# Causal attention of layers 0 and 3: several heads share a slot of 32 rows, and VectorE spreads q with a selector

## The chip, the cores and the metric

The kernel runs on one core of one Trainium2 chip. Its time is the device time of one execution in microseconds (us), the median of several runs. Lines (L1298) are those of the kernel before, TensorE is PE in the profile, VectorE is DVE, ScalarE is ACT, GpSimd is POOL, and the queue that issues the loads is SP (SyncE).

## The reference

Four layers, each `x = x + layernorm(attn(layernorm(x)))` and then the same with a feed-forward part, on rows of 128 channels in sequences of 256. Two of the eight parts hold the code at hand. Both are causal softmax attention with 16 heads of 8 channels:

```python
# layer 0, the attention inside its second part (routed experts follow)
q, k, v = jnp.split(x @ c_attn_w, 3, axis=-1)          # 16 heads of 8
att = jnp.einsum('bhqd,bhkd->bhqk', q, k) / jnp.sqrt(hd)
att = softmax(where(causal, att, -inf)); y = att @ v; y = y @ c_proj_w
# layer 3
k, q, v = jnp.split(x @ W_kqv.T, 3, axis=-1)
score = q @ k^T / sqrt(128) + slope[head] * (key - query)   # then softmax and @ v
```

The operands are float32. There are 32 sequences.

## The kernel before

The whole stack is one program of eight stages that run one after the other; the rows of x stay in SBUF. `causal_attn_stage` (L918) is used twice: in layer 0 with `inner=True` (its tiles are named l0t, its own layernorm and an output projection are within) and in layer 3 with `alibi=True` (l3a: a bias linear in the distance comes in through extra rows of q and k).

Two sequences (lanes 0 and 1) make a turn, there are 16 turns: the first, a hardware loop over the middle 14, and the last. A turn has 8 units, `u` 0 to 7: `g = u % 4` is a group of four heads, `n = u // 4` the lane. In each unit TensorE writes the four heads' scores into `pS` in two pairs, `p` 0 and 1; head `r` of a group uses the 32 rows `32 * r` to `32 * r + 31` of `qT` and `kT`, of which 8 held its channels (10 with the bias rows) and the rest zeros. So that every head of every group lies at the start of such a slot, q and k were made by four products each, one per group, with weights `wq`, `wk` spread to [128, 4, 128].

Each engine's program is written out by hand. TensorE, per unit `u`:

- scores of unit `u + 1`, pair 0 (`scores`, L1217; waits for `prob_ready`, the exponentials of unit `u`, pair 0), transposes of the probabilities of unit `u`, pair 0 (`transposes`, L1268), the transposes of the output of unit `u - 2` back to rows (`back_to_rows`, L1240; waits for `unit_copied`, ScalarE's copy of that output), a lane step `(u, 0)`;
- scores of unit `u + 1`, pair 1, transposes of pair 1, probabilities times v for unit `u - 1` (`weigh`, L1247), the third transposes, a lane step `(u, 1)`.

A lane step is one piece of the work for a whole sequence and uses the single bank `pL`: x transposed (x), q or k of two groups (q, k), v, and in layer 0 the output transposed (o) and projected (y). The table `LANE` says which stands where, for lane 1 in the first four units and lane 0 of the next turn in the last four:

```python
LANE = {(0, 0): ("q", 1, 0), (0, 1): ("q", 1, 1), (1, 0): ("k", 1, 0), (1, 1): ("k", 1, 1), (2, 0): ("v", 1),
        (3, 1): ("x", 0), (4, 0): ("q", 0, 0), (4, 1): ("q", 0, 1), (5, 0): ("k", 0, 0), (5, 1): ("k", 0, 1),
        (6, 0): ("v", 0), (7, 1): ("x", 1)}
```

Lane 0 of the first turn is made ahead of the loop, in the order of `START`, each step after VectorE has emptied `pL`.

VectorE, per unit: maxima of pair 0 (`tops`, L1082: two reductions L1086 and L1087, then `floor` L1088), `outputs` of unit `u - 2` (L1095, L1097), the reading of lane step `(u, 0)` (`copy_qk` L1065, `copy_v` L1076, `add_out`), maxima of pair 1, then a third of the next rows' layernorm (`front`, or `finish` of the old ones), and at the start of the next unit the reading of `(u, 1)`. ScalarE, per unit: copy of the transposed probabilities, four exponentials (L1376) of pair 0 of unit `u + 1`, copy, exponentials of pair 1, `copy_unit` (L1390) of unit `u - 1`, copy. SP loads the weights at the start of a stage (`load`), and VectorE waits for all of them.

Of the kernel before, what the change touches and what calls it, by code (L numbers as in the profile page):

```python
# [11 lines left out]
P = 128  # L12
SEQ = 256
# [904 lines left out]
def causal_attn_stage(nc, core, W, name, scale, load, n_loads, alibi, inner):  # L918
# [4 lines left out]

    U = 2 * GROUPS
    LANES = 2
    with ExitStack() as ctx:
        S = Stage(nc, ctx, name, LANES, core)
        wq = S.sb("wq", [P, GROUPS, P])
        wk = S.sb("wk", [P, GROUPS, P])
        wv = S.sb("wv", [P, P])  # L930
        wo = S.sb("wo", [P, P])
        ln_w = S.sb("ln_w", [P, 1])
        mask = S.sb("mask", [P, P], BF16)
        ident16 = S.sb("ident16", [P, P], BF16)
# [26 lines left out]

        LANE = {(0, 0): ("q", 1, 0), (0, 1): ("q", 1, 1), (1, 0): ("k", 1, 0), (1, 1): ("k", 1, 1), (2, 0): ("v", 1),
                (3, 1): ("x", 0), (4, 0): ("q", 0, 0), (4, 1): ("q", 0, 1), (5, 0): ("k", 0, 0), (5, 1): ("k", 0, 1),
                (6, 0): ("v", 0), (7, 1): ("x", 1)}
        if inner:
            LANE.update({(2, 1): ("o", 1), (3, 0): ("y", 1), (6, 1): ("o", 0), (7, 0): ("y", 0)})
        START = [("x", 0), ("q", 0, 0), ("q", 0, 1), ("k", 0, 0), ("k", 0, 1), ("v", 0), ("x", 1)]
        BY_ACT = "xo"  # L970

        def uses_of_turn(first, last):
# [54 lines left out]
        with nc.Block() as block:  # L1027
            @block.sync
            def _(eng):
                load(eng, weights_in, dict(wq=wq, wk=wk, wv=wv, wo=wo, ln_w=ln_w, mask=mask, ident16=ident16,  # L1030
                                           q_bias=q_bias, k_bias=k_bias))
                eng.wait_ge(weights_in, 16 * n_loads)

            @block.vector
            def _(eng):
# [26 lines left out]
                                                    S.back_rstd[:, n, t:t + 1], ALU.subtract, ALU.mult)  # L1062
                        ins.then_inc(inner_xn, 1)

                def copy_qk(t, what, n, b):  # L1065
                    tag = (what, n, b)
                    eng.wait_ge(*in_psum(t, tag))
                    dst = (qT if what == "q" else kT)[n][:, 2 * b:2 * b + 2, :]
                    src = pL[:, :].rearrange("p (g s) -> p g s", g=2)
                    if alibi:  # L1070
                        bias = (q_bias if what == "q" else k_bias)[:, 2 * b:2 * b + 2, :]
                        eng.tensor_tensor(dst, src, bias, ALU.add).then_inc(dve_read, 1)
                    else:
# [131 lines left out]
            def _(eng):  # L1205
# [82 lines left out]
                def project(t, before, x_turn, what, n, b=None):  # L1288
                    eng.wait_ge(*read(x_turn, ("x", n)))
                    if what == "v":  # L1290
                        lane_free(t, before, ("v", n))
                        for k in range(TILES):
                            ins = eng.matmul(pL[:, k * P:(k + 1) * P], S.xT[n][:, k * P:(k + 1) * P], wv[:, :],
                                             start=True, stop=True)
                    else:
                        lane_free(t, before, (what, n, b))
                        for h in range(2):
                            ins = eng.matmul(pL[:, h * SEQ:(h + 1) * SEQ], (wq if what == "q" else wk)[:, 2 * b + h, :],  # L1298
                                             S.xT[n][:, :], start=True, stop=True)
                    ins.then_inc(lane_in_psum, 1)  # L1300

                def rows_out(t, before, owner, n, tag):
# [135 lines left out]


def routed_block_stage(nc, core, W):  # L1440

    def load(eng, done, sb):
        for n in ("wq", "wk", "wv", "wo"):
            dst = sb[n][:, :] if n in ("wv", "wo") else sb[n][:, :, :]
            eng.dma_start(dst, W[f"L0_ffn_{n}"]).then_inc(done, 16)
        eng.dma_start(sb["ln_w"][:, :], W["L0_ffn_ln1_w"]).then_inc(done, 16)
        eng.dma_start(sb["mask"][:, :], W["causal_mask"]).then_inc(done, 16)
        eng.dma_start(sb["ident16"][:, :], W["ident16"]).then_inc(done, 16)

# [1714 lines left out]
def layout(inputs):  # L3164
# [40 lines left out]
    def spread(m):  # L3205

        o = np.zeros((128, 4, 4, 32), np.float32)
        o[:, :, :, 0:8] = m.reshape(128, 4, 4, 8)
        return o.reshape(128, 4, 128)
# [100 lines left out]
```

## Time and profile before

| | |
|---|---|
| median of 3 runs | 9178.86 us (9171.59 to 9181.33) |
| the profiled execution | 9176.2 us, span 9174.6 us |
| mean granted TensorE clock | 0.947 |
| TensorE busy | 7958.6 us (87%) |
| TensorE weight loads | 5654.9 us (62%) |
| VectorE busy | 6597.6 us (72%) |
| ScalarE busy | 5608.4 us (61%) |
| GpSimd busy | 1519.0 us (17%) |
| score products of layer 0, first and last start | 1612.6 and 2389.6 us |
| score products of layer 3, first and last start | 8246.3 and 8998.2 us |

Shares are of the whole span and average over eight stages; times in the trace count from the start of the span. A timeline row has the start, the time from the first start to the last end of the merged instructions, the engine, the line, the operation, what it writes and reads, how many, and in brackets how long the engine had been idle and what ended that. A product in float32 appears as several matmul records.

### The profile page before, as it was taken

The page shows a single profiled execution, that of the slowest core. Times are in us where ns is not written, and L with a number is a line of the kernel's source. Part 1 is how long each engine was busy: PE and PEld are TensorE (multiplying, and loading weights), DVE is VectorE, ACT ScalarE, POOL GpSimd, SP SyncE. Part 2 cuts the span into 40 slices and gives each one's busy share as a digit, 9 for nine tenths or more (in the row PEclk, how much of TensorE's full clock was granted, in tenths as well). Part 3 has the DMA queues.
Part 4 walks back from the last instruction along what each step waited for, and adds up shares of the span by engine and source line. Part 5 has one row for each costly group of instructions (what it writes and reads, how often), then busy time and mean ns, then how long its engine had stood idle before and what let it go on. Part 6 is the DMA issues. An engine that isn't in the chain of part 4 may idle for free. (4 is left out here: it accounts for less than half of the span.)

```text
span 9174.6 us, 154706 instructions
## 1 busy us (share of the span) xinstructions
PE 7958.6 (87%) x54586; PEld 5654.9 (62%) x54586; DVE 6597.6 (72%) x13012; ACT 5608.4 (61%) x9939; POOL 1519.0 (17%) x1289
## 2 busy tenths in 40 slices
PE   6778786999898888888879999588888888889998
PEld 5666665677675444444557776466665666657666
DVE  7999998677565999999942333777765666567776
ACT  6777776777544888888834443255553555427775
POOL 0000000000121001001001111244431334310002
PEclk9888988999999999999989999799999999989999
DMA  1000000000000122222220000000000000000000
GB/s 32 0 0 0 0 0 3 1 0 0 10 0 17 72 80 75 75 75 80 85 71 0 0 0 2 7 1 0 0 4 7 0 0 0 4 8 1 0 0 21
DMA packets 54628, 167.32 MB, mean 18 GB/s; under 512 B 8074, under 2 KB 31200, under 8 KB 37728
## 3 DMA queue, kind: packets, MB, share of 16 engines
q1 hardware_dynamic: 54496, 165.56, 5.0%
q8 instruction: 82, 1.34, 0.1%
q14 instruction: 50, 0.41, 0.0%
HBM read 157.13 MB, written 8.42 MB: 18 GB/s over the span
## 5 line engine op out<-in xcount | busy, mean ns | idle before, releaser
L1973 ACT ACTIVATE l1a_bond<-l1a_bond,l1a_pos 128x512 f32<-128x512 f32 x1024 | 656.0, 719 | 140.3 <-DVE l1a_bond L1704 139.3
L857 ACT ACTIVATE l1f_hT<-l1f_pH,l1f_b 128x512 f32<-128x512 f32 x512 | 351.9, 687 | 503.8 <-PE l1f_pH L776 495.5
L395 DVE TENSOR_TENSOR_SCAN l0a_state<-l0a_decay,l0a_drive 128x1024 f32<-128x1024 f32 x256 | 584.1, 2282 | 34.0 <-ACT l0a_decay L581 34.0
L1704 DVE TENSOR_TENSOR l1a_bond<-l1a_a_bond,l1a_b_bond_in 128x2048 f32<-128x2048 f32 x256 | 584.8, 2284 | 22.6 <-DVE l1a_prod L1665 12.5
L2480 POOL TENSOR_TENSOR l2t_inv<-l2t_n,minus_half 128x16 f32<-128x16 f32 x128 | 419.9, 3281 | 1041.5 <-DVE l2t_n L2385 1041.3
L711 DVE SCALAR_TENSOR_TENSOR l1f_r<-l1f_pY,l1f_gates,l1f_r 128x128 f32<-128x128 f32 x512 | 144.1, 344 | 623.0 <-PE l1f_pY L784 623.0
L1708 DVE TENSOR_TENSOR l1a_dmg<-l1a_a_dmg,l1a_b_dmg 128x2048 f32<-128x2048 f32 x256 | 584.8, 2284 | 0.0
L1792 PEld LDWEIGHTS l1a_p<-l1a_prod,ident 128*128 128x128 f32 x4096 | 471.5, 193 | 166.5 <-DVE l1a_prod L1665 131.8
L494 PE MATMUL l0a_pY<-l0a_prod,ident 128*128 128x256 f32 x2048 | 564.4, 425 | 1.1 <-DVE l0a_prod L400 1.1
L1792 PE MATMUL l1a_p<-l1a_prod,ident 128*128 128x128 f32 x4096 | 489.3, 278 | 76.0 <-DVE l1a_prod L1665 71.6
L575 ACT ACTIVATE l0a_dta<-l0a_dt,l0a_floor,l0a_a_neg 128x255 f32<-128x255 f32 x1024 | 528.4, 591 | 3.6 <-DVEq L352 3.6
L784 PEld LDWEIGHTS l1f_pY<-l1f_w,l1f_hT 128*128 128x128 f32 x4096 | 473.8, 192 | 39.6 <-issue 39.2
L1977 ACT ACTIVATE l1a_dmg<-l1a_dmg 128x2048 f32<-128x2048 f32 x256 | 487.6, 1905 | 0.0
L784 PE MATMUL l1f_pY<-l1f_w,l1f_hT 128*128 128x128 f32 x4096 | 479.1, 275 | 0.0
L494 PEld LDWEIGHTS l0a_pY<-l0a_prod,ident 128*128 128x128 f32 x2048 | 426.4, 219 | 64.8 <-DVE l0a_prod L400 1.5
L776 PE MATMUL l1f_pH<-l1f_xT,l1f_w 128*128 128x512 f32 x1024 | 461.9, 596 | 0.0
L2580 PE MATMUL l2t_pO<-l2t_v,l2t_probT 128*128 128x65 f32 (+1 forms) x3072 | 393.8, 273 | 1.6
L1376 ACT ACTIVATE l0t_prob<-l0t_pS,l0t_floor 128x128 f32<-128x128 f32 (+1 forms) x1024 | 347.3, 422 | 78.1 <-DVE l0t_floor L1088 77.9
L1376 ACT ACTIVATE l3a_prob<-l3a_pS,l3a_floor 128x128 f32<-128x128 f32 (+1 forms) x1024 | 347.3, 422 | 68.5 <-DVE l3a_floor L1088 68.1
L2580 PEld LDWEIGHTS l2t_pO<-l2t_v,l2t_probT 128*128 128x128 f32 (+1 forms) x3072 | 372.0, 190 | 23.3 <-issue 14.6
L1882 PE MATMUL l1a_pBond<-l1a_bond,l1a_w_bond 128*32 128x512 f32 x2048 | 287.5, 635 | 103.3 <-ACT l1a_bond L1973 97.5
L2383 DVE TENSOR_REDUCE l2t_n<-l2t_sq 128x16 f32<-128x1024 f32 x128 | 155.4, 1214 | 292.7 <-ACT l2t_sq L2679 292.7
(475 smaller groups left out, 19525.8 us busy)
## 6 DMA issues: line engine op xcount, KB each, us to landing
l1a_window<-val_rows SPq DMA_DIRECT2D x128, 1024.0 KB, 4.6
val_rows<-l1a_val SPq DMA_DIRECT2D x32, 128.0 KB, 1.9
out<-rows SPq DMA_DIRECT2D x1, 4096.0 KB, 15.9
l1f_w<-L_ffn_W SPq DMA_DIRECT2D x1, 2048.0 KB
l2t_wqkv<-L_ffn_wqkv SPq DMA_DIRECT2D x2, 768.0 KB, 4.5
l0a_w_conv<-L_attn_conv_w SPq DMA_DIRECT2D x1, 1024.0 KB, 5.0
l0a_pick<-bc_pick SPq DMA_DIRECT2D x1, 1024.0 KB, 6.9
l0f_w<-L_ffn_w SPq DMA_DIRECT2D x1, 1024.0 KB, 6.9
```

Source lines behind the costliest of these rows:

```text
L395: chain.link(eng.tensor_tensor_scan(out=state[k][:, :, :].rearrange("p g s -> p (g s)"), data0=decay[k][:, :, :].rearrange("p g s -> p (g ...
L494: ins = eng.matmul(pY[:, half, :], core.ident[:, :], prod[w % 2][:, g, :], start=(s == 0), stop=(s == STATES - 1))
L575: ins = eng.activation(dta[k][:, g, 1:SEQ], dt[n][:, half, 1:SEQ], ACT.Relu, bias=floor[:, 0:1], scale=a_neg[:, half, first + g:first + g ...
L776: eng.matmul(pH[k % 4][:, :], w1[:, e, c * P:(c + 1) * P], S.xT[0][:, :], start=True, stop=True).then_inc(h_in_psum, 1)
L784: ins = eng.matmul(pY[e % 2][:, t * P:(t + 1) * P], hT[e % 2][:, c, t * P:(t + 1) * P], w2[:, e * FC + c, :], start=(c == 0), stop=(c == F ...
L1376: ins = eng.activation(prob[u % 2][:, r, lo:hi], pS[:, r, lo:hi], ACT.Exp, bias=floor[u % 2][:, a, r:r + 1], scale=scale)
L1704: eng.tensor_tensor(bond[b % RING][:, :, :, :], windows_of(a_bond, b), b_bond_in[:, half, :, :].unsqueeze(1).to_broadcast([P, BATCH, SEQS, ...
L1708: eng.tensor_tensor(dmg[b % RING][:, :, :, :], windows_of(a_dmg, b), b_dmg[:, half, :, :].unsqueeze(1).to_broadcast([P, BATCH, SEQS, SEQ]) ...
L1792: ins = eng.matmul(p4[:, t * P:(t + 1) * P], core.ident[:, :], prod[k][:, j, :], start=(k == 0 and j == 0), stop=(k == 1 and j == RUN - 1))
L1973: ins = eng.activation(bond[b % RING][:, j, :, :], bond[b % RING][:, j, :, :], ACT.Gelu, bias=pos[:, k:k + 1])
L1977: eng.activation(dmg[b % RING][:], dmg[b % RING][:], ACT.Gelu).then_inc(dmg_act, 1)
L2580: ins = eng.matmul(pO[:, g, hh * (D + 1):(hh + 1) * (D + 1)], probT[u % 2][lo:P, b, r * P:(r + 1) * P], v[n][lo:P, kb, 4 * g + hh, :], sta ...
```

## The change

In layer 0 the weights of q and k are packed so that all 16 heads come out of one product each: slot `r` of 32 rows holds head `r` of the four groups, 8 rows each. k is stored as it comes, once for all groups (`kT` is [128, 1, 256]). For q, VectorE writes four copies, each multiplied with a column of `sel`, which is 1 in the 8 rows of its group and 0 elsewhere. The score product of a group runs over the same 32 rows as before; the other groups' rows of k meet zeros in q. A lane step of q and k together has one product each.

In layer 3 two groups share a slot (8 + 8 rows, and 2 + 2 rows for the bias), so q and k take two products each, in one step each, and VectorE makes q by four operations `q * sel + q_bias`.

`sel` is a new load in both stages, issued first. `wq`, `wk`, `kT` and `k_bias` get smaller, the scaling of `wq` and `wk` by the layernorm weight with them.

```diff
+    PACKS = 2 if alibi else 1
+    IN_PACK = GROUPS // PACKS
-        wq = S.sb("wq", [P, GROUPS, P])
-        wk = S.sb("wk", [P, GROUPS, P])
+        wq = S.sb("wq", [P, PACKS, P])
+        wk = S.sb("wk", [P, PACKS, P])
+        sel = S.sb("sel", [P, GROUPS])
-        k_bias = S.sb("k_bias", [P, GROUPS, SEQ]) if alibi else None
+        k_bias = S.sb("k_bias", [P, PACKS, SEQ]) if alibi else None
-        kT = [S.sb(f"kT{n}", [P, GROUPS, SEQ]) for n in range(LANES)]
+        kT = [S.sb(f"kT{n}", [P, PACKS, SEQ]) for n in range(LANES)]
...
         if inner:
-            LANE.update({(2, 1): ("o", 1), (3, 0): ("y", 1), (6, 1): ("o", 0), (7, 0): ("y", 0)})
-        START = [("x", 0), ("q", 0, 0), ("q", 0, 1), ("k", 0, 0), ("k", 0, 1), ("v", 0), ("x", 1)]
+            LANE = {(0, 0): ("q", 1), (2, 0): ("v", 1), (2, 1): ("o", 1), (3, 0): ("y", 1), (3, 1): ("x", 0),
+                    (4, 0): ("q", 0), (6, 0): ("v", 0), (6, 1): ("o", 0), (7, 0): ("y", 0), (7, 1): ("x", 1)}
+            START = [("x", 0), ("q", 0), ("v", 0), ("x", 1)]
+            LAST_QK = "q"
+        else:
+            LANE = {(0, 0): ("q", 1), (1, 0): ("k", 1), (2, 0): ("v", 1), (3, 1): ("x", 0), (4, 0): ("q", 0),
+                    (5, 0): ("k", 0), (6, 0): ("v", 0), (7, 1): ("x", 1)}
+            START = [("x", 0), ("q", 0), ("k", 0), ("v", 0), ("x", 1)]
+            LAST_QK = "k"
...
-                def copy_qk(t, what, n, b):
-                    tag = (what, n, b)
-                    eng.wait_ge(*in_psum(t, tag))
-                    dst = (qT if what == "q" else kT)[n][:, 2 * b:2 * b + 2, :]
-                    src = pL[:, :].rearrange("p (g s) -> p g s", g=2)
-                    if alibi:
-                        bias = (q_bias if what == "q" else k_bias)[:, 2 * b:2 * b + 2, :]
-                        eng.tensor_tensor(dst, src, bias, ALU.add).then_inc(dve_read, 1)
+                def copy_qk(t, what, n):
+                    eng.wait_ge(*in_psum(t, (what, n)))
+                    packs = pL[:, :].rearrange("p (a s) -> p a s", a=2)
+                    if inner:
+                        eng.tensor_copy(kT[n][:, 0, :], packs[:, 1, :])
+                        ins = eng.tensor_tensor(qT[n][:, :, :], packs[:, 0, :].unsqueeze(1).to_broadcast([P, GROUPS, SEQ]),
+                                                sel[:, :].unsqueeze(2).to_broadcast([P, GROUPS, SEQ]), ALU.mult)
+                    elif what == "k":
+                        ins = eng.tensor_tensor(kT[n][:, :, :], packs, k_bias[:, :, :], ALU.add)
                     else:
-                        eng.tensor_copy(dst, src).then_inc(dve_read, 1)
+                        for g in range(GROUPS):
+                            ins = eng.scalar_tensor_tensor(out=qT[n][:, g, :], in0=packs[:, g // IN_PACK, :],
+                                                           scalar=sel[:, g:g + 1], in1=q_bias[:, g, :],
+                                                           op0=ALU.mult, op1=ALU.add)
+                    ins.then_inc(dve_read, 1)
...
-                            eng.matmul(pS[:, r, lo:hi], q, kT[n][rows, g, 0:keys], start=(lo == 0), stop=True,
+                            eng.matmul(pS[:, r, lo:hi], q, kT[n][rows, g // IN_PACK, 0:keys], start=(lo == 0), stop=True,
...
+                        if inner:
+                            pair_of = (wq[:, 0, :], wk[:, 0, :])
+                        else:
+                            w = wq if what == "q" else wk
+                            pair_of = (w[:, 0, :], w[:, 1, :])
                         for h in range(2):
-                            ins = eng.matmul(pL[:, h * SEQ:(h + 1) * SEQ], (wq if what == "q" else wk)[:, 2 * b + h, :],
-                                             S.xT[n][:, :], start=True, stop=True)
+                            ins = eng.matmul(pL[:, h * SEQ:(h + 1) * SEQ], pair_of[h], S.xT[n][:, :], start=True, stop=True)
...
+        eng.dma_start(sb["sel"][:, :], W["L3_attn_sel"]).then_inc(done, 16)
...
+        eng.dma_start(sb["sel"][:, :], W["L0_ffn_sel"]).then_inc(done, 16)
```

VectorE in layer 0, from the outputs in unit 0 to the maxima in unit 1 of the loop body, before (BN_STATS and BN_AGGR are the next rows' layernorm):

```order
L1095 RECIPROCAL l0t_rden<-l0t_pO 128x8
L1097 TENSOR_TENSOR l0t_r<-l0t_pO,l0t_rden 128x2x32
L1067 REGISTER_ALU
L1074 COPY l0t_qT<-l0t_pL 128x512
L1085 REGISTER_ALU
L1086 TENSOR_REDUCE l0t_highest<-l0t_pS 128x2
L1087 TENSOR_REDUCE l0t_highest<-l0t_pS 128x2
L1088 TENSOR_SCALAR l0t_floor<-l0t_highest 128x2x2
```

and in the changed kernel:

```order
L1107 RECIPROCAL l0t_rden<-l0t_pO 128x8
L1109 TENSOR_TENSOR l0t_r<-l0t_pO,l0t_rden 128x2x32
L1073 ISA
L1076 COPY l0t_kT<-l0t_pL 128x256
L1077 TENSOR_TENSOR l0t_qT<-l0t_pL,l0t_sel 128x1024
L1097 REGISTER_ALU
L1098 TENSOR_REDUCE l0t_highest<-l0t_pS 128x2
L1099 TENSOR_REDUCE l0t_highest<-l0t_pS 128x2
L1100 TENSOR_SCALAR l0t_floor<-l0t_highest 128x2x2
```

The copy of two groups' q has become the copy of all of k and the 128x1024 product for q, both ahead of the second pair's maxima; the three later copies of q and k are gone.

TensorE in layer 0, from the back-transposes of unit 0 to those of unit 1, before:

```order
L1243 MATMUL l0t_pO<-ident,l0t_oU 128x128 x2
L1289 ISA
L1298 MATMUL l0t_pL<-l0t_xT,l0t_wq 128x256 x2
L1224 REGISTER_ALU
L1232 MATMUL l0t_pS<-l0t_kT,l0t_qT 128x128 x2
...
L1277 MATMUL l0t_pT<-ident,l0t_prob 128x128 x4
L1213 ISA
L1298 MATMUL l0t_pL<-l0t_xT,l0t_wq 128x256 x2
L1224 REGISTER_ALU
L1232 MATMUL l0t_pS<-l0t_kT,l0t_qT 128x128 x2
```

and in the changed kernel:

```order
L1254 MATMUL l0t_pO<-ident,l0t_oU 128x128 x2
L1300 ISA
L1314 MATMUL l0t_pL<-l0t_xT,l0t_wq 128x256
L1314 MATMUL l0t_pL<-l0t_xT,l0t_wk 128x256
L1235 REGISTER_ALU
L1243 MATMUL l0t_pS<-l0t_kT,l0t_qT 128x128 x2
...
L1288 MATMUL l0t_pT<-ident,l0t_prob 128x128 x4
L1235 REGISTER_ALU
L1243 MATMUL l0t_pS<-l0t_kT,l0t_qT 128x128 x2
```

The first lane step has a q and a k product, and the third transposes are followed by score products at once.

## Rows read from the trace of the kernel before

**Rows 1.** Windows: stretch, length; PE, PEld, DVE, ACT, POOL busy; clock, DMA, GB/s

```profile
2037.00:2086.00 49.00, 49.00 (x489) 34.62 (x488) 34.45 (x106) 38.09 (x101) 3.61 (x8) 1.00 0.00 0
8330.00:8900.00 570.00, 570.00 (x5729) 398.91 (x5729) 410.08 (x1226) 449.89 (x1179) 43.47 (x97) 1.00 0.00 0
3000.00:3100.00 100.00, 84.19 (x575) 46.82 (x572) 94.71 (x63) 85.23 (x107) 5.09 (x2) 0.91 0.20 74
```

**Rows 2.** Timeline (start, us, engine, line), TensorE, layer 0, units 0 and 1

```profile
2012.68 0.92 PE L1232 MATMUL l0t_pS<-l0t_kT,l0t_qT 32*128 32x128 f32 x8
...
2015.59 1.03 PE L1298 MATMUL l0t_pL<-l0t_xT,l0t_wq 128*128 128x256 f32 x4
2016.55 0.92 PE L1232 MATMUL l0t_pS<-l0t_kT,l0t_qT 32*128 32x128 f32 x8
...
2018.08 0.38 PE L1243 MATMUL l0t_pO<-ident,l0t_oU 128*128 128x128 f32 x2
...
2019.26 0.92 PE L1232 MATMUL l0t_pS<-l0t_kT,l0t_qT 32*128 32x128 f32 x8
```

**Rows 3.** Timeline, TensorE, layer 3, unit 2 to 3 and unit 0

```profile
8646.84 0.92 PE L1232 MATMUL l3a_pS<-l3a_kT,l3a_qT 32*128 32x128 f32 x8
...
8649.84 0.92 PE L1232 MATMUL l3a_pS<-l3a_kT,l3a_qT 32*128 32x128 f32 x8
...
8651.69 0.92 PE L1232 MATMUL l3a_pS<-l3a_kT,l3a_qT 32*128 32x128 f32 x8
...
8660.70 1.03 PE L1298 MATMUL l3a_pL<-l3a_xT,l3a_wq 128*128 128x256 f32 x4
```

**Rows 4.** Timeline, VectorE, layer 0, units 0 and 1

```profile
2013.98 0.42 DVE L1086 TENSOR_REDUCE l0t_highest<-l0t_pS 128x2 f32<-128x256 f32 x1 [0.34 <-PE l0t_pS L1236]
...
2020.55 0.42 DVE L1086 TENSOR_REDUCE l0t_highest<-l0t_pS 128x2 f32<-128x256 f32 x1
...
2023.05 0.33 DVE L1057 COPY l0f_rows<-l0t_xn 128x128 f32 x2
```

**Rows 5.** Timeline, ScalarE, layer 0, unit 0

```profile
2016.47 0.39 ACT L1390 COPY l0t_oU<-l0t_pO 128x256 f32<-128x256 f32 x1
```

**Rows 6.** Groups by form, VectorE: count, busy us, mean ns, idle before, releasers

```profile
L395 DVE TENSOR_TENSOR_SCAN l0a_state<-l0a_decay,l0a_drive 128x1024 f32<-128x1024 f32 x256 | 584.1, 2282 | 34.0 <-ACT l0a_decay L581 34.0
L359 DVE TENSOR_TENSOR l0a_drive<-l0a_pB,l0a_dtu 128x1024 f32<-128x1024 f32 x256 | 311.7, 1218 | 31.0 <-PE l0a_pB L480 18.7 <-DVE l0a_bc L351 6.6
L1078 DVE COPY l0t_v<-l0t_pL 128x256 f32<-128x256 f32 x32 | 13.6, 425 | 8.0 <-DVE l0t_r L1097 6.2 <-PE l0t_pL L1293 1.4
L367 DVE SCALAR_TENSOR_TENSOR l0a_y<-l0a_u,l0a_skip,l0a_pY 128x256 f32<-128x256 f32 x64 | 27.7, 474 | 2.1 <-PE l0a_pY L494 2.1
```

**Rows 7.** Timeline, VectorE, end of layer 0's first stage

```profile
1577.07 0.87 DVE L367 SCALAR_TENSOR_TENSOR l0a_y<-l0a_u,l0a_skip,l0a_pY 128x256 f32<-128x256 f32 x2 [2.09 <-PE l0a_pY L494]
```

**Rows 8.** Timeline, VectorE, layer 3, unit 0

```profile
8659.08 0.42 DVE L1086 TENSOR_REDUCE l3a_highest<-l3a_pS 128x2 f32<-128x256 f32 x1 [0.35 <-PE l3a_pS L1236]
```

**Rows 9.** Timeline, ScalarE, layer 3, unit 0

```profile
8661.57 0.39 ACT L1390 COPY l3a_oU<-l3a_pO 128x256 f32<-128x256 f32 x1
```

**Rows 10.** Timeline, layer 0, ahead of the loop

```profile
1600.62 0.68 DVE L1074 COPY l0t_qT<-l0t_pL 128x512 f32<-128x512 f32 x1
...
1610.22 1.19 PE L1293 MATMUL l0t_pL<-l0t_wv,l0t_xT 128*128 128x128 f32 x4 [0.88 <-DVE l0t_kT L1074]
...
1614.72 1.65 PE L1232 MATMUL l0t_pS<-l0t_kT,l0t_qT 32*128 32x128 f32 x8
```

**Rows 11.** Timeline, layer 3, ahead of the loop

```profile
8243.10 0.69 DVE L1072 TENSOR_TENSOR l3a_kT<-l3a_pL,l3a_k_bias 128x512 f32<-128x512 f32 x1 [2.23 <-PE l3a_pL L1298]
...
8243.94 1.19 PE L1293 MATMUL l3a_pL<-l3a_wv,l3a_xT 128*128 128x128 f32 x4 [0.88 <-DVE l3a_kT L1072]
```

**Rows 12.** Timeline, loads of layer 0 and layer 3

```profile
1587.67 0.43 SPq L1448 DMA_DIRECT2D l0t_ident<-ident  x1
...
8228.11 0.43 DVE L1044 TENSOR_SCALAR l3a_wq<-l3a_wq 128x512 f32<-128x512 f32 x1 [6.69 <-DMA l3a_ident<-ident]
```

More of the change, by code:

```diff
@@ L960, in causal_attn_stage @@
              "unit_read", "o_ready"))
-        LANE = {(0, 0): ("q", 1, 0), (0, 1): ("q", 1, 1), (1, 0): ("k", 1, 0), (1, 1): ("k", 1, 1), (2, 0): ("v", 1),
-                (3, 1): ("x", 0), (4, 0): ("q", 0, 0), (4, 1): ("q", 0, 1), (5, 0): ("k", 0, 0), (5, 1): ("k", 0, 1),
-                (6, 0): ("v", 0), (7, 1): ("x", 1)}
         if inner:
-            LANE.update({(2, 1): ("o", 1), (3, 0): ("y", 1), (6, 1): ("o", 0), (7, 0): ("y", 0)})
-        START = [("x", 0), ("q", 0, 0), ("q", 0, 1), ("k", 0, 0), ("k", 0, 1), ("v", 0), ("x", 1)]
+            LANE = {(0, 0): ("q", 1), (2, 0): ("v", 1), (2, 1): ("o", 1), (3, 0): ("y", 1), (3, 1): ("x", 0),
[7 more added lines that the diff above has]
+            LAST_QK = "k"
         BY_ACT = "xo"
@@ L1029, in _ @@
             def _(eng):
-                load(eng, weights_in, dict(wq=wq, wk=wk, wv=wv, wo=wo, ln_w=ln_w, mask=mask, ident16=ident16,
+                load(eng, weights_in, dict(sel=sel, wq=wq, wk=wk, wv=wv, wo=wo, ln_w=ln_w, mask=mask, ident16=ident16,
                                            q_bias=q_bias, k_bias=k_bias))
@@ L1159, in _ @@
                         front(0, n, step)
-                for what in "qk":
-                    for b in range(2):
-                        copy_qk(START_TURN, what, 0, b)
+                for tag in START[1:-2]:
+                    copy_qk(START_TURN, *tag)
                 copy_v(START_TURN, 0)
@@ L1219, in scores @@
                     if u == 0 and p == 0:
-                        eng.wait_ge(*read(before, ("k", 0, 1)))
+                        eng.wait_ge(*read(before, (LAST_QK, 0)))
                     elif u == GROUPS and p == 0:
-                        eng.wait_ge(*read(t, ("k", 1, 1)))
+                        eng.wait_ge(*read(t, (LAST_QK, 1)))
                     if u:
@@ L1286, in rows_in, with project @@
                     ins.then_inc(lane_in_psum, 1)
-                def project(t, before, x_turn, what, n, b=None):
+                def project(t, before, x_turn, what, n):
                     eng.wait_ge(*read(x_turn, ("x", n)))
@@ L1295, in project @@
                     else:
-                        lane_free(t, before, (what, n, b))
+                        lane_free(t, before, (what, n))
+                        if inner:
[3 more added lines that the diff above has]
+                            pair_of = (w[:, 0, :], w[:, 1, :])
                         for h in range(2):
-                            ins = eng.matmul(pL[:, h * SEQ:(h + 1) * SEQ], (wq if what == "q" else wk)[:, 2 * b + h, :],
-                                             S.xT[n][:, :], start=True, stop=True)
+                            ins = eng.matmul(pL[:, h * SEQ:(h + 1) * SEQ], pair_of[h], S.xT[n][:, :], start=True, stop=True)
                     ins.then_inc(lane_in_psum, 1)
@@ L1354, in _ @@
                 rows_in(START_TURN, None, 0, 0)
-                for tag in START[1:6]:
+                for tag in START[1:-1]:
                     project(START_TURN, None, START_TURN, *tag)
@@ L1435, in load @@
         eng.dma_start(sb["ident16"][:, :], W["ident16"]).then_inc(done, 16)
-    causal_attn_stage(nc, core, W, "l3a", float(P) ** -0.5, load, 7, True, False)
+    causal_attn_stage(nc, core, W, "l3a", float(P) ** -0.5, load, 8, True, False)
 def routed_block_stage(nc, core, W):
     def load(eng, done, sb):
+        eng.dma_start(sb["sel"][:, :], W["L0_ffn_sel"]).then_inc(done, 16)
         for n in ("wq", "wk", "wv", "wo"):
@@ L1451, in routed_block_stage @@
         inner_rows(nc, ctx, core, "l0f_rows")
-        causal_attn_stage(nc, core, W, "l0t", float(HEAD) ** -0.5, load, 7, False, True)
+        causal_attn_stage(nc, core, W, "l0t", float(HEAD) ** -0.5, load, 8, False, True)
         routed_ffn_stage(nc, core, W)
@@ L3203, in layout, with halves @@
     w["L0_ffn_ln2_w"] = np.repeat(a["L0_ffn_ln2_w"][:, None], 8, axis=1)
[L3205 to L3209, printed above, removed]
-    c_attn = a["L0_ffn_c_attn_w"]
-    w["L0_ffn_wq"], w["L0_ffn_wk"], w["L0_ffn_wv"] = spread(c_attn[:, 0:128]), spread(c_attn[:, 128:256]), c_attn[:, 256:]
+    def halves(m):
+        o = np.zeros((128, 2, 4, 32), np.float32)
+        for g in range(4):
+            o[:, g // 2, :, 8 * (g % 2):8 * (g % 2) + 8] = m.reshape(128, 4, 4, 8)[:, g]
+        return o.reshape(128, 2, 128)
+    c_attn = a["L0_ffn_c_attn_w"]
+    pack = lambda m: m.reshape(128, 4, 4, 8).transpose(0, 2, 1, 3).reshape(128, 1, 128)
+    w["L0_ffn_wq"], w["L0_ffn_wk"], w["L0_ffn_wv"] = pack(c_attn[:, 0:128]), pack(c_attn[:, 128:256]), c_attn[:, 256:]
+    slot = np.arange(128) % 32 // 8
+    w["L0_ffn_sel"] = (slot[:, None] == np.arange(4)[None, :]).astype(np.float32)
+    w["L3_attn_sel"] = (slot[:, None] == np.arange(4)[None, :] % 2).astype(np.float32)
     w["L0_ffn_wo"] = a["L0_ffn_c_proj_w"]
@@ L3215, in layout @@
     kqv = a["L3_attn_W_kqv"].T
-    w["L3_attn_wk"], w["L3_attn_wq"], w["L3_attn_wv"] = spread(kqv[:, 0:128]), spread(kqv[:, 128:256]), kqv[:, 256:]
+    w["L3_attn_wk"], w["L3_attn_wq"], w["L3_attn_wv"] = halves(kqv[:, 0:128]), halves(kqv[:, 128:256]), kqv[:, 256:]
     slopes = np.array([1.0 / (2.0 ** 8) ** ((h + 1) / 16.0) for h in range(16)]) * 128.0 ** 0.5
     at = np.arange(256)
-    bq, bk = np.zeros((4, 32, 4, 256)), np.zeros((4, 32, 4, 256))
+    bq, bk = np.zeros((4, 32, 4, 256)), np.zeros((4, 32, 2, 256))
     for h in range(16):
-        bq[h % 4, 8, h // 4], bk[h % 4, 8, h // 4] = 1.0, slopes[h] * at
-        bq[h % 4, 9, h // 4], bk[h % 4, 9, h // 4] = -slopes[h] * at, 1.0
-    w["alibi_q"], w["alibi_k"] = (b.reshape(128, 4, 256).astype(np.float32) for b in (bq, bk))
+        r, g = h % 4, h // 4
+        row = 16 + 2 * (g % 2)
+        bq[r, row, g], bk[r, row, g // 2] = 1.0, slopes[h] * at
+        bq[r, row + 1, g], bk[r, row + 1, g // 2] = -slopes[h] * at, 1.0
+    w["alibi_q"], w["alibi_k"] = bq.reshape(128, 4, 256).astype(np.float32), bk.reshape(128, 2, 256).astype(np.float32)
     row = np.arange(128)
```

## The prediction

> **What bounds the kernel now.** I read the windows first, because shares over the whole span mix eight stages. In layer 0's attention stage (tiles l0t, 1597 to about 2406 us) and layer 3's (l3a, 8231 to 9002 us) TensorE is busy for the whole of a window: 49.00 of 49.00 us and 570.00 of 570.00, at granted clock 1.00, while VectorE has 34.45 of 49 and ScalarE 38.09 [rows 1]. A busy TensorE is not proof, as matmul ends are modelled, so I read its timeline second. In unit 0 (a unit is four heads of one sequence, in two pairs) the second pair's score products start at 2012.68, in unit 1 the first pair's at 2016.55 and the second's at 2019.26 [rows 2]. In the first gap stands a q step of the lane (from 2015.59, 1.03 us), in the second a k step. In layer 3 the same code has a place where no lane step stands: from the second pair of one unit to the first of the next 3.00 us (8646.84 to 8649.84), from first to second pair 1.85 us (to 8651.69) [rows 3]. This is the key reading: the schedule does run faster when a lane step is absent, so its price is the difference of two intervals, and softmax on VectorE and ScalarE did not hold that stretch.
>
> **What is removed, in the loop.** Layer 0 issued four q and k steps per sequence and now has one (a q and a k product, as long as a step was); steps (0,1), (1,0) and (1,1) of a unit half go. Price: 2012.68 to 2016.55 is 3.87 against 3.00, so 0.87; 2016.55 to 2019.26 is 2.71 against 1.85, so 0.86; the second k step stands in the same gap as the second q step, 0.87. Together 2.60 us [rows 2, 3]. Layer 3 keeps two of four steps, (0,0) and (1,0), and loses two of 0.87: 1.74 us. Each stage handles 32 sequences (two in each of 16 turns), the first one's q and k ahead of the loop, so 31 times: 80.6 and 53.9 us if nothing else moves.
>
> **What VectorE gets instead, and the new stall.** In unit 0 VectorE copied half of q, 0.69 us at this size [rows 11], and then sat 0.34 us, until 2013.98, for the scores of which it takes maxima [rows 4]; so the copy began at 2012.95. Now it copies 128x256 of k and writes 128x1024 of q, each product times a selector, ahead of those maxima. Prices: copy 0.425; a 128x1024 tensor_tensor with a PSUM operand and a broadcast one 1.218 [rows 6]. Two scalar_tensor_tensor of 474 ns [rows 6] took 0.87 together, so neighbours overlap by 0.08 [rows 7]. That is 0.425 + 1.218 - 0.08 = 1.56 us, to 2014.51, and with the usual 0.03 the maxima start at 2014.54: 0.56 late. Everything behind them on ScalarE follows: its second exponentials of the unit, then the copy of the previous unit's output, which ended at 2016.86 [rows 5] and now ends at 2017.42. TensorE waits for that copy before it transposes the output back. Its new clock: next unit at 2012.68 + 3.00 = 2015.68, back-transposes 1.53 later (2016.55 to 2018.08, [rows 2]), at 2017.21. A hand-over to TensorE takes 0.15 (8243.79 to 8243.94, [rows 11]), so it can start only at 2017.57: **a stall of 0.36 us** where before there was none. The exponentials of the second pair end before that, so the scores behind add nothing. In unit 1 VectorE's maxima and the normalisation of the next rows run from 2020.55 to 2023.38, 2.83 us [rows 4]; the next maxima now come 3.00 us after those, so this work just fits, with 0.17 us to spare.
>
> Layer 3: four scalar_tensor_tensor of 128x256 are 4 x 0.474 - 3 x 0.08 = 1.66 us where 0.69 stood [rows 7, 8]; the old one ended 0.35 before 8659.08 and began at 8658.04, the new four end at 8659.70, maxima at 8659.73, 0.65 late. The output copy ended at 8661.96 [rows 9], now 8662.61, plus 0.15 is 8662.76; TensorE would be there at 8660.70 + 0.09 + 1.53 = 8662.32 (0.09: its changeover to scores, 2015.68 - 2015.59) [rows 3]. Stall 0.44 us. The k step's 0.69 us in unit 1 stays under score products as before.
>
> In the loop: 31 x (2.60 - 0.36) = 69.4 us, and 31 x (1.74 - 0.44) = 40.3 us.
>
> The Trainium skill, page "Perfetto Trace Analysis", section "Optimizing Scalar/DVE Operations", speaks against this order: where VectorE is not saturated but causes bubbles on other engines, instructions broken up may let work finish sooner. With the q product split and its parts behind the maxima the sum would lose both stalls and be 24.8 us better; the rows above make the long product worth its place all the same.
>
> **Ahead of the loop** projections run one behind the other, VectorE waiting for each. Layer 0: the first q copy starts at 1600.62, v's product at 1610.22 [rows 10]. Now 1600.62 + 1.56 + 0.15 = 1602.33, so 7.9 us. Layer 3: a step is 2.23 of waiting and 0.69 of work, the fourth starts at 8243.10 [rows 11], so the first at 8234.34. Now 8234.34 + 1.66 + 2.23 + 0.69 + 0.15 = 8239.07 against 8243.94: 4.9 us. **Loads:** the selector is one more issue on SP's queue, ahead of the others, and moves each landing by one issue, 0.43; layer 0 waits for the last one, issued at 1587.67 [rows 12]. I take -0.4. In layer 3 VectorE waited 6.69 us for the loads [rows 12]; k_bias and both weights are half as large, which I put at +1.0 (bounds -0.4 and +2). The scaling of smaller weights gains under 0.5 and is taken as nothing.
>
> **Sum:** 69.4 + 40.3 + 7.9 + 4.9 + 0.6 = 123.1 us. The profiled execution took 9176.2, so 9053.1; it lies 2.7 under the median of 9178.86. I say 9054.
>
> **Bounds.** Best: the stalls do not appear: 31 x 4.34 + 13.4 = 148 us, 9028. Worst price of the selector product: the scan over 128x1024, 2.282 us [rows 6], slower by a second pass over each element. I take 1.218, since that row too has a PSUM operand and a broadcast, and the only difference is that here both are broadcast.
>
> **Rivals.**
> *No stall* (0.07): ScalarE or VectorE has slack that I read as none, and the maxima catch up. For it: VectorE's 14.5 idle us of 49. Against: output copy and back-transposes are tied as above. 9028.
> *Slow spread* (0.12): the selector product costs 2.28, or VectorE's work of unit 1 overruns its 0.17 us. At 2.28 the maxima are 1.62 late, the stall is 1.42, 31 x 1.06 = 33 us are lost: 9086. Against it, every 128x1024 form of [rows 6] apart from the scan.
> *Hidden anyway* (0.03): TensorE's products were fillers in time that softmax needs, and the 3.00 and 1.85 of layer 3 do not hold in unit 1. Then only the part ahead of the loop stays: 9163, within 0.2%.
> *Slower* (0.03): TensorE's clock falls. It sat at 1.00 in both stages without a gap [rows 1]; with the new stalls it is idle 0.36 of some 22 us. At half clock eight score products take 1.65 instead of 0.92 us [rows 2, 10], 1.79 times, so a half turn of 22.3 us grows by 17.6; the gain of 123 is gone once 7 of 62 half turns run so. In the window 3000 to 3100, TensorE busy 84%, the clock was 0.91 [rows 1], that is 18% of the time at half: 11 half turns, 194 us, 9247. Against it: 98% busy is nearer to the windows at 1.00.
> The Trainium skill, page "TensorE: Matmul & The Clock Gate", Part 1, has the clock held down by default and released by activity, so that work taken off TensorE can cost clock. By that rule, too, idle times this short should not bring it down; no run here shows where it would.
>
> **How the numbers follow.** Forecast 0.75, no stall 0.07, slow spread 0.12, hidden 0.03, clock 0.03. The first three are faster: 0.94; hidden is the same (0.03); clock slower (0.03). 0.2% is 18 us, about what a measurement of this kernel can tell from no change. The range goes from just under "no stall" to just above "slow spread": 9025 to 9092.
>
> **What would show it.** In the profile after: score pairs of layer 0's unit 1 about 1.85 + 0.36 and 3.00 apart; 128x1024 selector product near 1.22 us; maxima behind it about 0.6 us later after the scores than elsewhere; a gap on TensorE of 0.3 to 0.5 us ahead of the back-transposes of unit 1 (and 5), none in units 2, 3; clock 1.00. The stages should be about 77 and 46 us shorter (with their starts). I am wrong if unit 1 takes over 5.6 us in layer 0, if the stall is in another place, or if any stage outside these two moves by more than a few us.

## The result, and the profile after

The changed kernel takes **9041.27 us** (median of 4 runs, 9035.14 to 9044.85), the kernel before, with one more run, 9178.47. The ratio is **0.9851**, 95% interval 0.9834 to 0.9868: 137 us faster, where 125 were forecast (9054, range 9025 to 9092). The profiled execution took 9040.63 us, its span is 9038.9.

The page of the changed kernel: its span, and the busy time of the engines.

```profile
span 9038.9 us, 153236 instructions
PE 7822.3 (87%) x53946; PEld 5545.3 (61%) x53946; DVE 6543.7 (72%) x12980; ACT 5590.6 (62%) x9939; POOL 1518.1 (17%) x1289
```

The windows of the changed kernel, one within each attention stage (layer 0, layer 3) and one in layer 1, columns as in [rows 1]:

```profile
1957.00:2005.00 48.00, 48.00 (x511) 33.44 (x509) 34.43 (x109) 41.04 (x110) 3.61 (x8) 1.00 0.00 0
8250.00:8820.00 570.00, 568.08 (x5888) 391.02 (x5886) 422.11 (x1332) 472.89 (x1256) 46.54 (x104) 1.00 0.00 0
2917.00:3017.00 100.00, 82.50 (x580) 46.26 (x581) 95.54 (x63) 86.00 (x107) 5.09 (x2) 0.95 0.21 73
```

The clock is still 1.00 in both stages, and TensorE still looks all but saturated: in layer 3 it shows 1.92 us idle in 570. So the stall that was forecast must be looked for in the timeline. The stage's length is easier: the weight loads of the score products, with their first and last start (min/median/max of one in ns ahead of that), in the changed kernel's tiles.

```profile
L1243 PEld LDWEIGHTS l0t_pS<-l0t_kT,l0t_qT x2048: 181/187/333, 1606.1 to 2308.1; 32*128 32x128 f32 x187
L1243 PEld LDWEIGHTS l3a_pS<-l3a_kT,l3a_qT x2048: 181/187/333, 8156.1 to 8862.5; 32*128 32x128 f32 x187
```

From first to last that is 702.0 and 706.4 us, where the kernel before had 777.0 and 751.9 (1612.6 to 2389.6, 8246.3 to 8998.2): **75.0 and 45.5 us gained in the loops**. The starts of the two stages, from the first load's issue (1584.93 and 8219.64 before, 1586.50 and 8136.24 changed) to the first score product, give 8.1 and 6.8 us more. Together 135.4, against 135.7 between the two spans. The stretches between these differ by up to 2.6 us either way and nearly cancel; the last section shows how much an untouched stage can differ between executions.

TensorE's timeline in the changed kernel, layer 0, units 0 and 1 (answers to [rows 2]):

```profile
2011.96 0.92 PE L1243 MATMUL l0t_pS<-l0t_kT,l0t_qT 32*128 32x128 f32 x8
...
2014.96 0.92 PE L1243 MATMUL l0t_pS<-l0t_kT,l0t_qT 32*128 32x128 f32 x8
...
2016.05 0.61 PE L1288 MATMUL l0t_pT<-ident,l0t_prob 128*128 128x128 f32 x4
2016.65 0.44 PE L1254 MATMUL l0t_pO<-ident,l0t_oU 128*128 128x128 f32 x2
2017.02 0.92 PE L1243 MATMUL l0t_pS<-l0t_kT,l0t_qT 32*128 32x128 f32 x8
```

The gap from which a lane step went is 3.00 us, to the hundredth what layer 3 had in its empty places [rows 3]. The next is 2.06 instead of 1.85. Most of the difference sits ahead of the back-transposes (L1254): they start 0.60 after the transposes of the probabilities, one unit earlier (2010.17 to 2010.61) 0.44. The other 0.05 is behind their start: the next scores come 0.37 later instead of 0.32. The same place in layer 3 of the changed kernel:

```profile
8564.69 0.92 PE L1243 MATMUL l3a_pS<-l3a_kT,l3a_qT 32*128 32x128 f32 x8
...
8567.69 0.92 PE L1243 MATMUL l3a_pS<-l3a_kT,l3a_qT 32*128 32x128 f32 x8
...
8568.78 0.61 PE L1288 MATMUL l3a_pT<-ident,l3a_prob 128*128 128x128 f32 x4
8569.48 0.44 PE L1254 MATMUL l3a_pO<-ident,l3a_oU 128*128 128x128 f32 x2
8569.76 1.03 PE L1314 MATMUL l3a_pL<-l3a_xT,l3a_wk 128*128 128x256 f32 x4
8570.72 0.92 PE L1243 MATMUL l3a_pS<-l3a_kT,l3a_qT 32*128 32x128 f32 x8
```

3.00, then 3.03 us with a k step, where the kernel before has 2.71 with one. The back-transposes start 0.70 behind the transposes instead of 0.44. So the stall is there, at the instruction named, but 0.21 and 0.32 us in these two units (a half turn on, 2037.10 to 2039.12 and 8589.96 to 8592.94, it is 0.17 and 0.27). VectorE's timeline of the changed kernel shows what precedes it, in layer 0 (answers to [rows 4]) and, behind the second "...", in layer 3 ([rows 8]):

```profile
2012.26 0.42 DVE L1076 COPY l0t_kT<-l0t_pL 128x256 f32<-128x256 f32 x1 [0.24 <-PE l0t_pL L1314]
2012.60 1.21 DVE L1077 TENSOR_TENSOR l0t_qT<-l0t_pL,l0t_sel 128x1024 f32<-128x1024 f32 x1
2013.73 0.41 DVE L1098 TENSOR_REDUCE l0t_highest<-l0t_pS 128x2 f32<-128x256 f32 x1
...
2021.31 0.42 DVE L1098 TENSOR_REDUCE l0t_highest<-l0t_pS 128x2 f32<-128x256 f32 x1 [0.17 <-PE l0t_pS L1247]
...
8564.99 1.66 DVE L1083 SCALAR_TENSOR_TENSOR l3a_qT<-l3a_pL,l3a_sel,l3a_q_bias 128x256 f32<-128x256 f32 x4 [0.24 <-PE l3a_pL L1314]
8566.56 0.41 DVE L1098 TENSOR_REDUCE l3a_highest<-l3a_pS 128x2 f32<-128x256 f32 x1
```

The maxima come 1.77 us after their scores started (2011.96 to 2013.73), before it was 1.30 (2012.68 to 2013.98): 0.47 late. In layer 3 it is 1.87 (8564.69 to 8566.56), before 1.29 (8657.79 to 8659.08): 0.58 late. The reduction starts 0.08 us *before* the product ahead of it ends by its own duration (2012.60 + 1.21 = 2013.81). Row 2021.31 has the 0.17 us of slack in unit 1, as forecast. ScalarE's copy of the output, in layer 0 and in layer 3 of the changed kernel (answers to [rows 5, 9]):

```profile
2016.21 0.39 ACT L1405 COPY l0t_oU<-l0t_pO 128x256 f32<-128x256 f32 x1
...
8569.04 0.39 ACT L1405 COPY l3a_oU<-l3a_pO 128x256 f32<-128x256 f32 x1
```

It ends at 2016.60, and the back-transposes start at 2016.65; 8569.43 and 8569.48 in layer 3. The hand-over is **0.05 us** here.

The two new operations, in the groups by form of the changed kernel (columns as in [rows 6]):

```profile
L1083 DVE SCALAR_TENSOR_TENSOR l3a_qT<-l3a_pL,l3a_sel,l3a_q_bias 128x256 f32<-128x256 f32 x128 | 53.1, 478 | 9.2 <-PE l3a_pL L1314 8.9
L1077 DVE TENSOR_TENSOR l0t_qT<-l0t_pL,l0t_sel 128x1024 f32<-128x1024 f32 x32 | 38.9, 1214 | 0.0
```

1214 ns where 1218 was taken; two broadcast operands cost no more than one.

### The profile page after: what moved, and what is told of

It is laid out like the page before. It is cut to its first block and busy times, and to the rows that moved or that the text cites. A ratio compares the mean times of both kernels' runs of the same rounds, so it can differ in the third digit from the quotient of the medians.

```text
span 9038.9 us, 153236 instructions
## 1 busy us (share of the span) xinstructions
PE 7822.3 (87%) x53946; PEld 5545.3 (61%) x53946; DVE 6543.7 (72%) x12980; ACT 5590.6 (62%) x9939; POOL 1518.1 (17%) x1289
## 5 line engine op out<-in xcount | busy, mean ns | idle before, releaser
L2400 DVE TENSOR_REDUCE l2t_n<-l2t_sq 128x16 f32<-128x1024 f32 x128 | 155.4, 1214 | 292.5 <-ACT l2t_sq L2696 292.5
```

## The experiments

The theory: each half turn gains the price of its lane steps (2.60 and 1.74 us) and loses a stall, 0.18 us (2.60 - 75.0 / 31) in layer 0 and 0.27 (1.74 - 45.5 / 31) in layer 3; the stall is the lateness of the second pair's maxima, passed on by ScalarE's copy of the output. All lengths below are first to last start of the weight loads of the score products, which doesn't depend on what the other stages do. The first four kernels ran once each, on one chip, where the kernel before took 9173.17 us in its one run; the last three ran on another. So what the first four show rests on their traces and lengths, and their times only go with them.

**Layer 0 alone.** Layer 3 gets back the stage, weights and biases of the kernel before:

```diff
-        causal_attn_stage(...)            # layer 3
+        causal_attn_stage_old(...)        # the stage of the kernel before, with wq, wk in four groups
```

> Layer 0 as in the changed kernel, layer 3 as before. Measure: from the first to the last start of score products (layer 0: 777.0 us before, 702.0 changed; layer 3: 751.9 and 706.4). Theory (each stage is bound by its own TensorE stream, no coupling): layer 0 stays at 702, layer 3 returns to 752, the stage from its first load to the next stage's first load to 793; time about 9041 + 52 = 9093. Rival (part of the gain comes from elsewhere, the clock or the placement of the program): one of the two numbers off by over 3 us.

Measured: 9093.34 us; layer 0's scores 702.2 us, layer 3's 751.7, its stage 792.5. Each half of the change stands by itself: against the one run of the kernel before, 79.8 us of the gain are layer 0's.

**One more VectorE operation.** The reading of q gets a further copy (layer 0) or a further scalar_tensor_tensor (layer 3) ahead of the second pair's maxima, into a tile that nothing reads; the output is the same.

```diff
+        more = S.sb("more", [P, SEQ])
...
+                        eng.tensor_copy(more[:, :], packs[:, 1, :])
...
+                        eng.scalar_tensor_tensor(out=more[:, :], in0=packs[:, 0, :], scalar=sel[:, 0:1], in1=q_bias[:, 0, :],
+                                                 op0=ALU.mult, op1=ALU.add)
```

> Changed kernel, with one more VectorE operation ahead of the maxima of pair 1 (a 128x256 copy in layer 0, about 0.34 us more; one more scalar_tensor_tensor in layer 3, about 0.40 us), written to a spare tile. Theory (the long read of q sets the stall through ScalarE's output copy): the stall of unit 1 grows one for one, 0.18 to 0.52 in layer 0, 702.0 + 31 x 0.34 = 712.5 us between first and last scores; 0.27 to 0.67 in layer 3, 706.4 + 12.4 = 718.8. Rival (the stall has another cause, VectorE has slack here): 702 and 706.

Measured: 9066.47 us; 712.9 and 718.4 us. That is 0.35 and 0.39 us per half turn, what the added operations take (0.42 and 0.47 less an overlap of 0.08). Now the trace names the cause itself, in unit 1 of layer 0:

```profile
2021.57 0.44 PE L1258 MATMUL l0t_pO<-ident,l0t_oU 128*128 128x128 f32 x2 [0.32 <-ACT l0t_oU L1409]
```

ScalarE's copy ended at 2021.51, 0.06 earlier. TensorE pays every tenth of a microsecond that VectorE is later here: the stall is real, and no slack is left on that chain.

**A lane step's products put back.** Two products of 128x256 into `pL`, which nothing reads, at one of the places that were emptied; VectorE's work and the output stay as they are.

```diff
+                def idle_step(t, before, at):
+                    n = 1 if at[0] < U // 2 else 0
+                    tag = ("q" if at == (0, 1) or at == (4, 1) else LAST_QK, n)
+                    if tag in t.tags:
+                        eng.wait_ge(*read(t, tag))
+                        for h in range(2):
+                            eng.matmul(pL[:, h * SEQ:(h + 1) * SEQ], wk[:, 0, :], S.xT[n][:, :], start=True, stop=True)
...
+                    if at in ((0, 1), (4, 1)):        # the other kernel: ((1, 1), (5, 1))
+                        idle_step(t, before, at)
```

> Changed kernel, with a q step's two 128x256 products put back on TensorE alone at steps (0,1) and (4,1), results not used. Theory (a step is worth 0.87 us of TensorE's stream, and the stall behind it is a wait for ScalarE that this work would cover): plus 0.87 less the stall, layer 0 0.69 x 31 = 21 us, 723; layer 3 0.60 x 31 = 19 us, 725. Rival A (stall and products add up): 27 us each, 729 and 733. Rival B (products were fillers, hidden by softmax): 702 and 706.

> Changed kernel, with two 128x256 products put back on TensorE alone at steps (1,1) and (5,1), behind the stall. Theory: 0.87 x 31 = 27 us in each stage, nothing covered: 729 and 733 us between first and last scores. Rival B (fillers): 702 and 706.

At (1,1) and (5,1): 9103.33 us, 729.1 and 733.2 us. That is 27.1 and 26.8 us more, 0.87 for each of 31 half turns: the full price of a step. So the places that the change empties were not filler in softmax's time, which refutes "hidden anyway".

At (0,1) and (4,1): 9078.88 us, 723.1 and 727.0 us, only 21.1 and 20.6 more. TensorE's timeline of this kernel in layer 3:

```profile
8594.71 0.92 PE L1243 MATMUL l3a_pS<-l3a_kT,l3a_qT 32*128 32x128 f32 x8
...
8597.61 1.03 PE L1339 MATMUL l3a_pL<-l3a_xT,l3a_wk 128*128 128x256 f32 x4
8598.58 0.92 PE L1243 MATMUL l3a_pS<-l3a_kT,l3a_qT 32*128 32x128 f32 x8
...
8601.29 0.92 PE L1243 MATMUL l3a_pS<-l3a_kT,l3a_qT 32*128 32x128 f32 x8
```

3.87 with the step, and behind it 2.71 again, not 3.03. The product fills the time in which TensorE would wait for the output copy, so the stall is gone and the step costs 0.87 less the stall. It confirms the stall's size from a third side: 27.1 - 21.1 is 6.0 us, 0.19 per half turn, in layer 0, from two kernels that differ in the place alone. In layer 3 the length came out 2 us above the 725 expected; the last section shows why.

**Late maxima avoided: q's product split.** The copy of k and groups 0 and 1 stay ahead of the second pair's maxima, groups 2 and 3 go behind them. Another kernel puts all of q's product behind them, and the changed kernel ran beside both on the same chip.

```diff
-                def copy_qk(t, what, n):
+                def copy_qk(t, what, n, part=None):
+                    groups = range(GROUPS) if part is None else (range(0, 2) if part == 0 else range(2, GROUPS))
...
+                        if LANE.get((u, 0), " ")[0] == "q" and LANE[(u, 0)] in t.tags:
+                            copy_qk(t, *LANE[(u, 0)], part=1)
```

> VectorE's reading of q in the loop is split: the copy of k and the selector product of groups 0 and 1 (layer 3: two of four scalar_tensor_tensor) stay ahead of the second pair's maxima, groups 2 and 3 go behind them. Theory (the stall of 0.18 and 0.27 us per half turn is the lateness of those maxima, passed on by ScalarE's output copy to the back-transposes): maxima only about 0 to 0.1 us later than in the kernel before, the stall goes. From first to last score product l0t 702.0 - 31 x 0.18 = 696.4 us, l3a 706.4 - 31 x 0.27 = 698.0; the kernel 14 us under the changed one, about 9027. The Trainium skill, page 'Perfetto Trace Analysis', section 'Optimizing Scalar/DVE Operations', points the same way. Rival (the second half, put behind the maxima, makes unit 1's maxima late, and they hold TensorE instead; or each half pays a fixed part again): stages as long as in the changed kernel, 702 and 706 us, or longer.

> All of q's product goes behind the second pair's maxima (layer 0 keeps the copy of k ahead of them; layer 3 puts all four scalar_tensor_tensor behind). Theory: the stall at the back-transposes goes as with the split; unit 1's first maxima come about 0.3 us (layer 0) and 0.8 us (layer 3) later than they could, which ScalarE's work ahead of its exponentials covers: l0t 697 us, l3a 698. Rival (the late first maxima hold the exponentials and then TensorE): l0t 705 us, l3a up to 721 us, so longer than in the changed kernel (702.0 and 706.4).

> The changed kernel as it is, beside the two splits on the same chip, for a direct comparison. From first to last score product l0t 702 us and l3a 706.4; about 9041 us, ratio to the kernel before 0.985.

| | median, us | ratio to before (95%) | layer 0 | layer 3 |
|---|---|---|---|---|
| changed kernel again | 9040.46 (9039.41 to 9041.65, 4 runs) | 0.9855 (0.984 to 0.987) | 702.1 | 710.3 |
| product split | 9030.89 (9027.63 to 9035.63, 5 runs) | 0.9846 (0.9832 to 0.9859) | 696.6 | 698.2 |
| all of it behind | 9029.48 (9023.97 to 9036.14, 5 runs) | 0.9843 (0.983 to 0.9857) | 696.8 | 699.0 |

The kernel before took 9172.85 us here (9 runs). VectorE and, behind the second "...", TensorE in layer 3 of the split kernel:

```profile
8557.63 0.88 DVE L1088 SCALAR_TENSOR_TENSOR l3a_qT<-l3a_pL,l3a_sel,l3a_q_bias 128x256 f32<-128x256 f32 x2 [0.24 <-PE l3a_pL L1324]
8558.64 0.42 DVE L1104 TENSOR_REDUCE l3a_highest<-l3a_pS 128x2 f32<-128x256 f32 x1
...
8559.77 0.87 DVE L1088 SCALAR_TENSOR_TENSOR l3a_qT<-l3a_pL,l3a_sel,l3a_q_bias 128x256 f32<-128x256 f32 x2
...
8557.35 0.92 PE L1253 MATMUL l3a_pS<-l3a_kT,l3a_qT 32*128 32x128 f32 x8
...
8560.35 0.92 PE L1253 MATMUL l3a_pS<-l3a_kT,l3a_qT 32*128 32x128 f32 x8
...
8563.06 0.92 PE L1253 MATMUL l3a_pS<-l3a_kT,l3a_qT 32*128 32x128 f32 x8
```

The maxima are back at 1.29 us after their scores (8557.35 to 8558.64), and the gaps are 3.00 and 2.71: **no stall**. The loops take 5.4 and 8.2 us less than in the changed kernel's first profile, 5.6 and 8.4 were expected. With all of the product behind, VectorE and TensorE show in layer 3:

```profile
8558.81 1.65 DVE L1088 SCALAR_TENSOR_TENSOR l3a_qT<-l3a_pL,l3a_sel,l3a_q_bias 128x256 f32<-128x256 f32 x4
...
8561.06 0.39 DVE L1104 TENSOR_REDUCE l3a_highest<-l3a_pS 128x2 f32<-128x256 f32 x1
...
8559.38 0.92 PE L1253 MATMUL l3a_pS<-l3a_kT,l3a_qT 32*128 32x128 f32 x8
...
8562.09 0.92 PE L1253 MATMUL l3a_pS<-l3a_kT,l3a_qT 32*128 32x128 f32 x8
```

Now unit 1's first maxima are late, 1.68 after their scores instead of 1.29, and it costs nothing: the next scores still come 2.71 behind. The reason expected for this, work that ScalarE has ahead of these exponentials, is not what the trace shows. ScalarE is idle for 0.58 us before they start at 8562.28, which is 2.90 after their scores; in the split kernel it is 2.55 (8560.35 to 8562.90). So 0.35 us of the lateness reaches the exponentials. They end at 8563.63, and TensorE needs them only for the scores at 8565.09: the slack is on TensorE's side, 1.4 us. Behind the second pair's exponentials stands the output copy, for which TensorE is already waiting, and there is none.

The Trainium skill's page "Perfetto Trace Analysis", section "Optimizing Scalar/DVE Operations", says that breaking up instructions may let work finish sooner where they cause bubbles on other engines. No run here shows a gain from breaking up alone: the last kernel moves layer 0's product in one piece and layer 3's four operations as they are, and does as well as the split one. What counted was the place, not the size of the piece.

Both versions beat both kernels: the split one is 9.6 us under the changed one by the medians, with no overlap of their runs on this chip. That is 0.1%, and in its first measurement the changed kernel once took 9035.14, less than the slowest run of either; the firm evidence is the intervals and the loops. The two of them can't be told from each other.

## Why the prediction was right, point by point

- **The price of a lane step** (0.87, 0.86, 0.87) was right: the emptied gap is 3.00 us in both stages, and a product put back costs 27.1 and 26.8 us, against 31 x 0.87 = 27.0.
- **The selector product and the four operations**: 1.218 forecast, 1.214 measured; 1.66 forecast, 1.66 measured. "Slow spread" did not happen.
- **The stall** was at the instruction, by the chain and in the units foretold, but its size was off: 0.36 and 0.44 us were the terms, 0.18 and 0.27 were measured. Two numbers of its working failed. "A hand-over to TensorE takes 0.15" was read ahead of the loop; at the back-transposes it is 0.05 (2016.60 to 2016.65). And "with the usual 0.03" behind the product was wrong in sign: the maxima overlap it by 0.08, as in [rows 7], so they were 0.47 and 0.58 late, not 0.56 and 0.65. Each is about 0.1 us, and together they are the 0.18 and 0.17 by which the terms miss. In the loops: 75.0 and 45.5 us gained, 69.4 and 40.3 forecast. (The intervals shown give 0.19 and 0.29 as the mean of the two lanes; 0.18 and 0.27 come from the loops' whole lengths.)
- **Unit 1's slack** of 0.17 us: there, to the hundredth.
- **Ahead of the loop** 8.1 us in layer 0, where 7.9 - 0.4 = 7.5 was the term, and 6.8 in layer 3, where it was 4.9 + 1.0. In the changed kernel VectorE's wait for layer 3's loads ended at row

```profile
8142.92 0.29 DVE L1051 TENSOR_SCALAR l3a_wq<-l3a_wq 128x256 f32<-128x256 f32 x1 [4.91 <-DMA l3a_ident<-ident]
```

  and from the first issue to this row it is 6.68 us, where it was 8.47: 1.8, near the upper bound of 2.
- **The clock** was 1.00 in the windows within both loops, with stalls of 0.2 to 0.3 us, and in the kernel with the longer stall too, where TensorE shows 557.97 us busy in layer 3's 570. The rule cited from the Trainium skill, page "TensorE: Matmul & The Clock Gate", Part 1, that short idle times don't bring it down, is in line with that.
- **"No stall"** (9028) lay as far from the result as the forecast, since the stall was half as large as stated; it is the time that a kernel without the stall does take (9030.89 and 9029.48). So the changed kernel's time alone could not tell the two apart; the timeline and the experiments do.

The forecast of 9054 missed by 12.7 us: 11 from the two stalls, 0.6 and 0.9 from the starts.

## What to carry to other kernels

Where a step has company in the loop in one place and none in another, the difference of the two intervals is its price; it held here to the hundredth of a microsecond. When work goes from the engine that bounds to another, ask which of the helper's outputs has a strict consumer, and put the new work behind that output and not ahead of it: the same four operations cost 0.27 us a half turn in one place and nothing in the next. For stalls of a few tenths the hand-over must be read at the very instruction that waits, since it is as large as the answer and differs from place to place (next section).

## What the runs showed of the hardware

TensorE's hand-over (end of the operation waited for, to the start of the products) took 0.05 us at the back-transposes, behind ScalarE, and 0.15 ahead of the loop, behind VectorE [rows 11]. The engine that releases is not what makes the difference. In the changed kernel it is the other way round here, VectorE first and ScalarE behind the "...":

```profile
1579.54 0.69 DVE L370 SCALAR_TENSOR_TENSOR l0a_y<-l0a_y,l0a_z_gate 128x512 f32<-128x512 f32 x1
1580.29 1.16 PE L503 MATMUL l0a_pO<-l0a_w_out,l0a_y 128*128 128x128 f32 x8 [1.69 <-DVE l0a_y L370]
...
1598.04 0.37 ACT L1401 COPY l0t_xT<-l0t_pL 128x256 f32<-128x256 f32 x1 [26.17 <-PE l0t_pL L1296]
1598.55 1.19 PE L1314 MATMUL l0t_pL<-l0t_xT,l0t_wq 128*128 128x256 f32 x2 [0.55 <-ACT l0t_xT L1401]
```

From VectorE 0.06 (1580.23 to 1580.29), from ScalarE 0.14 (1598.41 to 1598.55). Nor is it the clock, which was 0.50 in 8249 to 8254 of the kernel before, where the scores at 8251.22 followed ScalarE's exponentials by 0.05. What the places with 0.14 or 0.15 share in the code (`project`, `rows_in`) is two waits in a row, while `back_to_rows` and the product at 1580.29 have one; no run changes the number of waits, so this cause is not shown.

Neighbouring VectorE operations overlap by about 0.08 us also when they are of different kinds and share nothing (2012.60 + 1.21 against 2013.73).

At the start of each of the two stages the granted clock is 0.50 (0.51 over layer 0's first 10 us of scores), and in layer 3 the time that it stays there differs between executions of the same code. First the changed kernel's windows in layer 3, whose scores start at 8156.1, then the same kernel's in its second profile, where they start at 8152.8:

```profile
8164.00:8169.00 5.00, 5.00 (x37) 3.34 (x36) 3.59 (x11) 2.78 (x8) 0.00 (x0) 0.79 0.01 2
8169.00:8174.00 5.00, 5.00 (x56) 3.52 (x53) 3.77 (x11) 4.76 (x15) 0.89 (x2) 1.00 0.02 5
```

```profile
8165.50:8170.50 5.00, 5.00 (x24) 3.53 (x22) 2.08 (x9) 3.49 (x10) 0.89 (x2) 0.50 0.02 5
8170.50:8175.50 5.00, 5.00 (x53) 3.29 (x53) 2.55 (x7) 3.08 (x9) 0.00 (x0) 0.92 0.00 0
```

Taking a window at 0.79 as 42% of its time at 0.50, full clock comes 10.0 us after the first scores in the one and 18.5 in the other. Eight score products take 1.65 us at half clock and 0.92 at full [rows 2, 10], so 8.5 us at half lose 8.5 x (1 - 0.92 / 1.65) = 3.8 us, and the loop took 3.9 more (710.3 against 706.4). TensorE shows busy for all of the 5 us at 0.50. By the same count full clock came 14.8 us after the first scores in the kernel with the products at (0,1), 4.8 later, worth 2.1 us: the 2 us by which it missed. Layer 1's attention, which no kernel here touches, also took between 1766.4 us (changed kernel, second profile) and 1777.9 (the one with the products at (1,1)), with 1774.4 in the split kernel, at a granted clock of 0.95 in the first and 0.94 in the other two. A spread of that size leaves room for medians that differ by 9.6 us where the two loops account for 13.6. Why the clock comes up later in one execution than in another was not found.
